# Two projections of an attention block in three reduced products each, and the turn of x one slot earlier

### What does this kernel compute?

```python
h = _layernorm(x, axis=-1) * (1 + ca) + sa
q = _lin(_lin(x, wq_w, wq_b), vq_w, vq_b)      # x here is h
k = _lin(_lin(x, wk_w, wk_b), vk_w, vk_b)
v = _lin(_lin(x, wv_w, wv_b), vv_w, vv_b)
scores = jnp.einsum('cbqh,cbkh->cbqk', q, k) / scale
attn = jax.nn.softmax(scores, axis=-1)
o = jnp.einsum('cbqk,cbkh->cbqh', attn, v)
x = x + ga * _lin(o, wo_w, wo_b)
```

### Which lines change?

The products of `w_fold` and `hT` for q and k of the third to the eighth pair are no longer one fp32 product, but three fp32r products (high by high, low by high, high by low) that are summed in the bank. For that ScalarE copies `hT` to fp32r in slot 1 (the high part), and VectorE subtracts it from `hT` in slot 1 (the low part), behind the slot's reduction and its routing work; q's product waits for that subtraction. The folded weights of q and k are split once, ahead of the first pair's slots. The transposition of x and ScalarE's modulated write to `hT` go from slot 1 to slot 0. From the third pair on x is no longer turned into `ps_a` but into the bank `ps_o[1]`, which the weighing uses in slots 2, 3, 6 and 7: the transposition waits until the bank's last contents are copied out, and the weighing of slot 2 waits until ScalarE has read x from it. Some semaphores are merged.

```diff
@@ names, tiles
+        hT_split = sb_a("hT_split", [D, 2, PT], F32R)
+        fold_split = {n: sb_a("fold_split_" + n, [P, 2, P], F32R) for n in "qk"}
...
+        def turned_x(p, h):
+            return (ps_a if p.no < 2 else ps_o[1])[:, h * S:h * S + S]
@@ VectorE
+            def h_low(p):
+                dve.wait_ge(s["ht_high"], p.no)
+                dve.tensor_tensor(hT_split[:, 1, :], hT[:, :], hT_split[:, 0, :].bitcast(F32), ALU.subtract).then_inc(s["ht_low"], 1)
...
                     if exists(p, -3):
                         route(p, c)
+                    if c == 1 and exists(p, 2):
+                        h_low(p.at(2))
...
+            dve.wait_ge(s["ht_high"], 1)
+            for qk in "qk":
+                last = dve.tensor_tensor(fold_split[qk][:, 1, :], w_fold[qk][:, :], fold_split[qk][:, 0, :].bitcast(F32), ALU.subtract)
+            last.then_inc(s["ht_low"], 1)
             each_pair(dve, body)
@@ ScalarE
-                    last = act.activation(hT[:, h * S:h * S + S], ps_a[:, h * S:h * S + S], ACT.Identity,
+                    last = act.activation(hT[:, h * S:h * S + S], turned_x(p, h), ACT.Identity,
                                           bias=mods[:, SA, bass.ds(b, 1)], scale=mods[:, CA, bass.ds(b, 1)])
...
+            def h_high(p):
+                act.wait_ge(s["ht_done"], p.no + 1)
+                act.wait_ge(s["k_done"], p.no)
+                act.activation(hT_split[:, 0, :], hT[:, :], ACT.Copy).then_inc(s["ht_high"], 1)
...
                     if exists(p, 2):
+                        if c == 0:
+                            h_write(p.at(2))
                         if c == 1:
-                            h_write(p.at(2))
+                            h_high(p.at(2))
...
+            for qk in "qk":
+                last = act.activation(fold_split[qk][:, 0, :], w_fold[qk][:, :], ACT.Copy)
+            last.then_inc(s["ht_high"], 1)
@@ TensorE
             def turn_x(p):
                 n = p.no
                 pe.wait_ge(s["xh_done"], n + 1)
-                if n < 2:
-
-                    if n:
-                        pe.wait_ge(s["ht_done"], n)
-                else:
-
-                    pe.wait_ge(s["m_copied"], 2 * (n - 2) + 2)
+                if n:
+                    pe.wait_ge(s["ht_done"], n)
+                if n > 2:
+                    pe.wait_ge(s["o_copied"], 4 * (n - 2))
                 for t in range(TILES):
-                    last = pe.transpose(ps_a[:, t * P:t * P + P], xh[:, t, :], ident[:, :])
+                    last = pe.transpose(turned_x(p, t // 2)[:, t % 2 * P:t % 2 * P + P], xh[:, t, :], ident[:, :])
                 last.then_inc(s["tp_done"], 1)
+
+            def three_products(bank, w, tok):
+
+                for n, (zw, zx) in enumerate(((0, 0), (1, 0), (0, 1))):
+                    last = pe.matmul(bank, w[:, zw, :], tok[:, zx, :], start=(n == 0), stop=(n == 2))
+                return last
...
-                pe.matmul(bank, w_fold[qk][:, :], hT[:, :], start=True, stop=True).then_inc(s[qk + "_done"], 1)
+                if n < 2:
+                    pe.matmul(bank, w_fold[qk][:, :], hT[:, :], start=True, stop=True).then_inc(s[qk + "_done"], 1)
+                else:
+                    pe.wait_ge(s["ht_low"], n)
+                    three_products(bank, fold_split[qk], hT_split).then_inc(s[qk + "_done"], 1)
...
+                if c == 2 and exists(p, 2):
+                    pe.wait_ge(s["ht_done"], p.no + 3)
...
                     if exists(p, 2):
-                        if c == 1:
+                        if c == 0:
                             turn_x(p.at(2))
```

More of the change, by code:

```diff
@@ L245, in program @@
         ps_b = psum("ps_b", [P, 512])
-        names = """ident_set dve_set pool_set w_loaded c_loaded x_first x_loaded x2_loaded b_loaded filled act_set
-            c_exped c_chain ct_done ct_copied setup_done mod_chain mods_ready tr_copied fold_copied bfold_done bfold_copied
-            bias_done stat_chain stat_done aggr_done guess_chain newton_step rstd_done xh_centred xh_done tp_done ht_done q_done k_done v_done
+        names = """ident_set pool_set w_loaded c_loaded x_first x_loaded x2_loaded b_loaded filled act_set
+            c_exped c_chain ct_done setup_done mod_chain mods_ready tr_copied fold_copied bfold_done bfold_copied
+            stat_chain stat_done aggr_done guess_chain newton_step rstd_done xh_centred xh_done tp_done ht_done q_done k_done v_done
             qhi_done qlo_done khi_done klo_done v_copied
             restacked0 restacked1 restacked2 mx_done mx_reduced m_high m_split mt_done m_copied mrow0 mrow1
-            s_done exp_done pv_done o_copied ot_done rec_done z_done zt_done zt_copied y_done y_copied bk_done x2_done
+            ht_high ht_low s_done exp_done pv_done o_copied ot_done rec_done z_done zt_done zt_copied y_done y_copied bk_done x2_done
             split_high split_low rwT_done rwT_copied gb_chain gb_stored gb_loaded sw_loaded ew_loaded consts2 pads_set pads_stored
@@ L731, in _ @@
             for p in range(BUFS):
-                dve.memset(V[p][:, :, :, :], 1.0).then_inc(s["dve_set"], 1)
+                dve.memset(V[p][:, :, :, :], 1.0).then_inc(s["filled"], 1)
             def ln1_stats(p):
@@ L1021, in _ @@
             dve.wait_ge(s["ct_done"], 1)
-            dve.tensor_copy(cT[:, :], ps_a[:, 0:B]).then_inc(s["ct_copied"], 1)
+            dve.tensor_copy(cT[:, :], ps_a[:, 0:B]).then_inc(s["c_chain"], 1)
             dve.wait_ge(s["x_first"], 2 * DMA)
@@ L1043, in _ @@
             dve.wait_ge(s["b_loaded"], B_ALL)
-            dve.tensor_copy(wvb_bc[:, :], b_in["wv"][:, 0:1].broadcast_to([P, P])).then_inc(s["bias_done"], 1)
+            dve.tensor_copy(wvb_bc[:, :], b_in["wv"][:, 0:1].broadcast_to([P, P])).then_inc(s["fold_copied"], 1)
             ln1_stats(Pair(0, 1))
@@ L1060, in _ @@
                 dve.memset(mask[:, :, :], 1.0).then_inc(s["filled"], 1)
-            dve.wait_ge(s["filled"], 4)
+            dve.wait_ge(s["filled"], 4 + BUFS)
             for mask in (go_on, late_go_on):
@@ L1565, in _ @@
             pe.wait_ge(s["c_loaded"], 2 * DMA)
-            pe.wait_ge(s["ct_copied"], 1)
+            pe.wait_ge(s["c_chain"], 4)
             for k in range(6):
@@ L1791, in _ @@
             pe.matmul(ps_s[:, 0, 0, 1:2], wT["vk"][:, :], b_in["wk"][:, 0:1], start=True, stop=True)
-            pe.wait_ge(s["bias_done"], 1)
+            pe.wait_ge(s["fold_copied"], 2)
             pe.matmul(ps_o[0][:, 0:P], wvb_bc[:, :], wT["vv"][:, :], start=True, stop=True).then_inc(s["bfold_done"], 1)
-            pe.wait_ge(s["fold_copied"], 1)
             project(Pair(0, 0), "q", ps_b[:, :])
@@ L1797, in _ @@
             pe.wait_ge(s["bfold_copied"], 1)
-            pe.wait_ge(s["dve_set"], BUFS)
+            pe.wait_ge(s["filled"], 2 + BUFS)
             project_v(Pair(0, 0), bank_s[0])
@@ L1818, in _ @@
             each_pair(pe, body)
[L1819 to L1823, removed]
             def shared_chunk(g, c, block_par=None):
```

### Where does the old version spend its time?

How to read it: one execution, slowest core, us unless ns; L and a number is a source line. 1 busy time by engine, 2 the same in 40 slices (tenths; PEclk the granted TensorE clock), 3 DMA queues, 4 the chain that set the end, 5 groups by cost and what they waited for, 6 DMA issues and landing times.

```text
span 519.4 us, 11211 instructions
## 1 busy us (share of the span) xinstructions
PE 478.7 (92%) x3578; PEld 374.6 (72%) x3579; DVE 333.8 (64%) x851; ACT 224.1 (43%) x384; POOL 232.7 (45%) x420
## 2 busy tenths in 40 slices
PE   2866999999999999997999997999999999999985
PEld 2533555564656555576778877999999999999972
DVE  5569768787888798376766663444444445444457
ACT  3211666756666666764244442333233233333310
POOL 8505203364477656786367200344344334334340
PEclk9965999999999999999999999999999999999999
DMA  4836302243041401315941107677777777777778
GB/s 107 244 126 226 124 29 101 84 125 129 26 144 46 160 28 64 105 46 191 331 116 41 42 0 274 262 268 278 279 255 275 275 255 279 288 262 273 264 239 288
DMA packets 56907, 90.23 MB, mean 174 GB/s; under 512 B 8667, under 2 KB 34322, under 8 KB 56722
## 3 DMA queue, kind: packets, MB, share of 16 engines
q1 hardware_dynamic: 48134, 72.11, 39.3%
q0 software_dynamic: 4736, 10.05, 6.2%
q10 hardware_dynamic: 4000, 7.61, 4.5%
HBM read 21.72 MB, written 13.08 MB: 67 GB/s over the span
## 4 chain that ended last, share of the span: by engine, by line
PE 45%; DMA 3%; DVE 3%; SPq 2%; issue 1%; ACTq 1%; ACT 1%; DVEq 0%
PE ps_b L1937 12%; PE ps_mx L1909 10%; PE ps_s L1909 10%; PE ps_s L1846 6%; PE ps_mx L1822 3%; PE ps_o L1822 3%; DMA y_in<-results 2%; PE ps_o L1901 2%; SPq L293 1%; DMA h2T<-w_up 1%; ACTq L1513 1%; DVE hid_s L1118 1%; SPq L540 1%; PE ps_o L1973 0%; DVE tok_s L972 0%
## 5 line engine op out<-in xcount | busy, mean ns | idle before, releaser
L718 POOL DMA_INDIRECT results<-x_all x76 | 73.9, 972 | 143.6 <-DVE x_all L1271 131.5
L1537 ACT ACTIVATE act_g<-ps_mx 128x512 f32<-128x512 f32 x76 | 45.4, 598 | 110.4 <-PE ps_mx L1909 109.6
L1265 DVE TENSOR_TENSOR hid<-act_g,ps_s 128x512 f32<-128x512 f32 x76 | 52.3, 688 | 60.4 <-ACT act_g L1537 32.8
L787 DVE TENSOR_REDUCE mx<-ps_mx 128x4 f32<-128x1024 f32 x60 | 73.1, 1218 | 15.2 <-PE ps_mx L1626 15.2
L1361 ACT ACTIVATE probs<-ps_s 128x1024 f32<-128x1024 f32 x64 | 65.4, 1022 | 38.1 <-PE ps_s L1657 37.6
L664 POOL DMA_INDIRECT rows_sorted<-x_all,pos x64 | 65.1, 1017 | 26.1 <-issue 16.6
L1937 PE MATMUL ps_b<-w_down,hid 128*128 x608 | 74.2, 275 | 0.9 <-DVE x_all L1271 0.9
L1937 PEld LDWEIGHTS ps_b<-w_down,hid 128*128 128x128 f32 x608 | 70.8, 192 | 1.1 <-issue 1.1
L1909 PE MATMUL ps_mx<-rowsT,h2T 128*128 128x256 f32 x456 | 69.3, 287 | 2.1 <-DVE rowsT L1258 2.1
L1676 PE MATMUL ps_o<-probs,V 128*32 128x256 f32 x512 | 68.9, 389 | 0.0
L1909 PE MATMUL ps_s<-rowsT,h2T 128*128 128x256 f32 x456 | 66.0, 279 | 0.0
(11 more groups left out here) (286 smaller groups left out, 730.7 us busy)
## 6 DMA issues: line engine op xcount, KB each, us to landing
h2T<-w_gate SPq DMA_DIRECT2D x38, 512.0 KB
h2T<-w_up SPq DMA_DIRECT2D x38, 512.0 KB
x_all<-rows_sorted SPq DMA_DIRECT2D x38, 130.0 KB, 2.3
y_in<-results SPq DMA_DIRECT2D x8, 512.0 KB, 9.1
QS<-split_q_hi SPq DMA_DIRECT2D x14, 256.0 KB
KS<-split_k_hi SPq DMA_DIRECT2D x14, 256.0 KB
x<-in_L_attn_x_dram SPq DMA_DIRECT2D x1, 2048.0 KB, 8.0
h2T<-h2c SPq DMA_DIRECT2D x8, 256.0 KB, 2.4
```

The lines of the kernel that those rows point to most:

```text
L718: pool.indirect_dma_start(results, bass.IndirectOffsetOnAxis(ap=rows_in[k][:, m, ID_COL:ID_COL + 1].bitcast(U32), axis=0), y_rows[k][:, m, ...
L787: dve.tensor_reduce(mx[h][:, c // 2, :].rearrange("p (e g) -> p e g", e=2)[:, :, 2 * (c % 2):2 * (c % 2) + 2], bank, AX.X, ALU.max)\
L1265: dve.tensor_tensor(hid[par][:, 2 * h:2 * h + 2, :].rearrange("p c t -> p (c t)"), act_g[h][:, :], up_ps[h], ALU.mult)\
L1537: act.activation(act_g[h][:, :], gate_ps[h], ACT.Silu).then_inc(s["silu_done"], 1)
```

### How fast was the old version?

| what | value |
|---|---|
| median of 3 runs | 522.55 us (519.55 to 522.98) |
| the profiled execution's own time | 521.13 us |
| its span in the trace | 519.4 us |
| TensorE matmuls, busy | 478.7 us, 92% |
| VectorE, busy | 333.8 us, 64% |
| ScalarE, busy | 224.1 us, 43% |
| GpSimd, busy | 232.7 us, 45% |

### Did it help?

Change in run time: +0.46%.

The changed kernel takes 524.51 us (median of 20 runs, 522.32 to 527.67), the kernel before 522.49 us (median of 20 runs, 519.55 to 525.79). The ratio is 1.0046, with a 95% interval from 1.0026 to 1.0065, so the change costs 2.0 us by the medians and 1.4 to 3.4 us by the interval. The profiled execution of the changed kernel took 525.77 us with a span of 524.0 us.

The account below looks back on a forecast made before the run. TensorE was taken to bound the kernel where the change acts (39.75 of 40 us busy), VectorE close behind. Saving -2.4, waiting +3 and weight splitting +0.4 gave +1 us on 522.55, so 523.5 us, range 519.0 to 526.5.

Parts of the forecast that it names:

- a wait (+3 us): Before q's product, TensorE waits for VectorE's subtraction: about 6 us over four pairs, of which half, 3 us, was left.
- the saving (-2.4 us): q and k projections of six pairs: twelve products falling from 1.05 to 0.85 us, 12 x 0.2 = 2.4 us back.
- 0.4 us for splitting the weights: Ahead of the first slots: splitting the folded weights adds about 0.4 us.
- nothing for the move: Slot 0: the transposition costs the same 0.66 us there, so nothing is gained; it only gives the split its time.
- The sign and the mechanism: Whole kernel: slower by 1 us, as TensorE's waiting outweighs the shorter products; within 1% was given 0.88.
- I leave half, 3 us: Later waits for the maxima: VectorE catches up while TensorE stands, so they shrink and 3 of about 6 us remain.
- TensorE stands 1.2 to 1.8 us in each of four pairs: Slot 1 from the third pair on: subtraction ends near 169.4 to 170, q's product started at 168.15; about 6 us.
- ready in time: First two pairs: VectorE's subtraction, sized at 0.75 us, should be done before q's product needs it.
- the split of the shared weights: Slot 1 from the third pair on: occupies VectorE in one pair, routing in three, so TensorE waits 1.2 to 1.8 us.
- The other side: Low part always ready, earlier hT removes waits around slots 1 and 2: 0.35 us per product, 4.2 us saved, 518.3 us.

### Why was the prediction right in its direction and where it was wrong?

The main cause of the measured slowdown is that TensorE, which the attention keeps busy all the time, must now wait for VectorE's subtraction before q's product in each of six pairs. Putting that wait alone onto a kernel with the old fp32 products took the time from 520.63 to 525.94 us. From the exponential of slot 1 of the first pair to the last one of the eighth, "in the slots" below, it took the distance from 172.09 to 176.87 us. The work of splitting by itself costs almost nothing: with everything split but nothing read the kernel took 520.63 us, ratio 0.9983 to the kernel before.

- The forecast was a loss of 1 us, to 523.5 us, from a wait (+3 us) that outweighs the saving (-2.4 us), with 0.4 us for splitting the weights and nothing for the move. The measured loss is 2.0 us. The sign and the mechanism held, but that the size came out near is partly luck. By the medians the wait cost 5.3 us, the products gave 1.4 us, the splitting cost 0.1 us and the move gave 2.1 us. Wait and saving were both sized too kindly, by 3.3 us together, and the move that was put at nothing took 2.1 us of that away.
- The mis-sized term that matters most was "I leave half, 3 us", the share of about 6 us of waiting that VectorE's catching up would give back. With the wait alone put on, the six waits are 4.44 us, and the slots grow by 4.8 us: none is given back. There was little to give back: in the kernel before TensorE's waits for the maxima were 2.6 us in all, and from 60 to 220 us it was busy for 157.83 of 160 us. The waits for the maxima did not shrink either. They are 3.0 us in the changed kernel, against 2.6 us in the kernel whose split is not read. While TensorE stands, VectorE does the subtraction and begins the slot's reduction, and in the sixth pair it then waits 0.70 us itself, for ScalarE's work behind q's product.
- The pairs were wrong too. "TensorE stands 1.2 to 1.8 us in each of four pairs" held in two, the fifth and the sixth (1.34 and 1.33 us). The second and the fourth wait 0.21 us: the routing steps that stand in slot 1 begin only with the fifth pair. The first pair, taken as ready in time, waits 0.77 us, because ScalarE's exponential of slot 1 ran late there and the high part behind it. The third waits 0.79 us, and not for the split of the shared weights, which was over at 93.15 us, but because its subtraction ran beside GpSimd, as told below. Together it is 4.65 us instead of about 6.
- The saving was taken as 12 x 0.2 = 2.4 us. Each q product did save 0.19 us and each k product 0.16 us, 2.1 us in all, but only 1.3 us reach the end of the slots. In the second to the fifth pair k's 0.16 us are lost two slots later: in the fourth, for one, TensorE waits 0.36 us for the reduction in slot 5, and 0.21 us in the kernel with the fp32 products and the same wait. There VectorE sets the pace, with the normalisation, the residual addition and the reduction one behind the other. The Trainium skill, FP8 and Floating Point Precision, TensorE Precision Notes, says that a true fp32 product is four passes through the array; three products in place of four passes would be a quarter less, an estimate from that page. The trace shows somewhat less than that, 0.19 of 1.05 us or 18%, and both distances hold the change to the next kind of matmul.
- "Nothing is gained by" the move was wrong by the medians: with the move alone the kernel took 520.55 us, 0.9973 of the kernel before (0.9948 to 0.9999), 2.1 us less, though the interval reaches almost to no gain. In the slots it gives about 0.15 us per pair after the first, 0.8 us. There the transposition of x now follows another transposition, the one of the maxima: in the fourth pair the two cost 0.32 + 0.58 us from start to next start when apart (114.47 to 114.79 and 117.05 to 117.63 us) and 0.23 + 0.53 us together (114.66 to 114.89 and to 115.42 us). Where the other 1.3 us lie no run shows.
- The splitting was put at 0.4 us ahead of the slots; in the slots it is 0.5 us (172.09 against 171.58 us), and what it costs ahead of them can't be told from the clock's differences there.
- The other side, a low part that is always ready with 4.2 us saved, would have needed VectorE to be ahead. Putting the subtraction before the routing work shows how far that goes: 522.92 us, with the two long waits down to 0.21 us each, 1.4 us more waiting for the maxima, and no gain over the kernel before.

### What carries over to other kernels?

A shorter operation on the engine that bounds a stage can cost more than it brings if it needs an input that another nearly full engine makes just before. Price the wait first: find the point in the second engine's order where the new work stands, and count all that is ahead of it, since here every microsecond of that wait was paid in full while part of the saving was absorbed by the next wait. Count also how much the bounding engine waits already, because later waits can hardly give back more than that. Measure the parts one by one, the new work without its readers, then with the wait alone, then with the faster operation; here these three told +0.5, +4.8 and -1.3 us apart. Compare stretches over which the granted clock is the same.

### What did the runs show of the hardware?

VectorE and GpSimd hold each other up, and this has a part in three of the six waits, those of the third, the fifth and the sixth pair. In the third pair of the changed kernel (timeline):

```profile
94.95 1.04 POOL L645 TENSOR_TENSOR xh<-x,mv 128x512 f32<-128x512 f32 x1
...
95.27 1.27 DVE L778 TENSOR_TENSOR hT_split<-hT,hT_split 128x512 fp32r<-128x512 f32 x1 [0.30 <-ACT hT_split L1355]
...
96.07 1.37 POOL L648 TENSOR_TENSOR xh<-xh,rstd 128x512 f32<-128x512 f32 x1
...
96.69 0.93 PE L1615 MATMUL ps_a<-hT_split,fold_split_q 128*128 128x512 f32 x3 [0.79 <-DVE hT_split L778]
```

The subtraction takes 0.68 to 0.69 us elsewhere and 1.27 us here: it begins while GpSimd's operation runs (until 95.99 us) and ends 0.55 us after that. GpSimd's next operation then takes 1.37 us instead of 1.04. In the sixth pair, and likewise in the fifth, it is the two small copies L936 of the routing that are held: they are issued at 168.73 and end at 169.84 us, 0.10 us after GpSimd's operation, and the low part stands behind them. In the kernel before they are held in the same way (1.11 us from 167.55 us). In the eighth pair, with no GpSimd operation of that size beside them, the same copies take 0.23 us instead of 1.11 us:

```profile
211.78 0.23 DVE L936 COPY x_all<-top_w 128x2 f32<-128x2 f32 x2
```

How long the wait would be without this was not tried. A subtraction that came sooner would have run beside the same GpSimd operation, as in the third pair; had it ended 0.55 us behind that operation too, it would have been done at 170.29 us instead of 170.43 us, an estimate from these rows.

With the low part ahead of the routing, a subtraction of 0.70 us stretched GpSimd's operation from 1.04 to 1.43 us, and then a VectorE operation on 4 columns, 0.16 us otherwise, took 1.02 us and ended at 170.86 us, when GpSimd's had ended at 170.83 us. The Trainium skill, SBUF — State Buffer, Who interferes with whom, says that a VectorE instruction with two inputs in SBUF contends with a GpSimd instruction that reads SBUF; the subtraction, which took 0.58 us longer, agrees. The Trainium skill, SBUF — State Buffer, Who interferes with whom, says further that copies and tensor_scalar can enter a mode that takes the shared pair of ports, and that the engine which issues first then holds the pair for its whole instruction while the other blocks fully. The copies (0.88 us longer) and the operation on 4 columns (0.86 us longer) have one input each and end just after GpSimd's operation, as that would have it; the rows do not say in which mode they ran.
